# A factorised interaction kernel: all TensorE work in tiles of 64 rows by 32 columns

### Which function is being tuned?

```python
rows, cols = np.triu_indices(num_fields, k=1)
p = feat_emb[:, rows, :]
q = feat_emb[:, cols, :]
pij = jnp.einsum('bpe,dpe,bpd->bp', p, kernel, q)
return pij @ W.T + b
```

### What does the change do?

Every matmul of the loop becomes matmuls of 64 rows by 32 columns: a half of a unit is four of them (`half_terms`), side by side in the column strips of its half of the rows. A round of sums, and a part of y, is done on one half of the rows first (four matmuls), and on the other half later (four more), into the same PSUM bank; the second waits for the first (`sums_half_done`, `y_half_done`). `two_units` writes the order: one half of the round, then the two units' terms beginning on the other half of the rows, then the round's second half. Which half begins alternates. Each group has two such pairs of units: with the first goes a round of sums, with the second the second round of an in group or a part of y, if there is one. The places of the rounds (`VISITS`) and of y (`Y_AT`) change with it, the wait for the constants stands ahead of the first round of sums, and at the end the matmuls keep all 128 rows but 32 columns.

```diff
-VISITS = sorted((g + (3 if GROUPS[g][0] == "quad" else 1), [g]) for g in range(G))
-Y_AT = {5: [(0, 0), (0, 1)], 6: [(0, 2), (0, 3)], 8: [(1, 0), (1, 1)], 11: [(1, 2), (1, 3)]}
+VISITS = {g + (2 if kind == "in" else 4 if g + 1 in IN_GROUP else 3): g for g, (kind, a, u) in enumerate(GROUPS)}
+Y_AT = {27: (0, 0), 28: (0, 1), 29: (0, 2), 34: (0, 3), 35: (1, 0), 36: (1, 1), 37: (1, 2), 38: (1, 3)}
...
-            def unit_terms(t, g, i):
+            def half_terms(t, g, i, h, done):
...
-                if n >= TERM_RING:
+                if not done and n >= TERM_RING:
                     pe.wait_ge(products_ready, n - TERM_RING + 1)
-                for h in range(2):
-                    v, pr = (a, i // 2) if kind == "quad" else divmod(IN_UNITS[4 * a + i][h][0] // 2, 2)
-                    mm = pe.matmul(terms[n % TERM_RING][:, h, :], k_sb[64 * h:64 * h + 64, at:at + 128],
-                                   x_sb[64 * h:64 * h + 64, x_slot(t, v), pr, :], start=True, stop=True)
-                mm.then_inc(terms_ready, 1)
+                for q in range(4):
+                    mm = pe.matmul(terms[n % TERM_RING][32 * q:32 * q + 32, h, :],
+                                   k_sb[64 * h:64 * h + 64, at + 32 * q:at + 32 * q + 32],
+                                   x_sb[64 * h:64 * h + 64, x_slot(t, v), pr, :], start=True, stop=True,
+                                   tile_position=(64 * h, 32 * q), skip_group_check=True)
+                if done:
+                    mm.then_inc(terms_ready, 1)
...
+            def half_sums(t, g, c, h, second):
+                nonlocal rounds
+                if second:
+                    pe.wait_ge(sums_half_done, rounds)
+                elif c == 0:
+                    sum_wait(t, g)
+                mm = sum_rows(t, g, c, slice(64 * h, 64 * h + 64), 64 * h, not second)
+                if not second:
+                    mm.then_inc(sums_half_done, 1)
+                    rounds += 1
+                elif c == 1 or folded(t, g):
+                    mm.then_inc(groups_summed, 1)
...
+            def two_units(t, g, i, beside, h):
+                if beside:
+                    beside(h, False)
+                    half_terms(t, g, i, 1 - h, False)
+                    half_terms(t, g, i, h, True)
+                    half_terms(t, g, i + 1, 1 - h, False)
+                    half_terms(t, g, i + 1, h, True)
+                    beside(1 - h, True)
+                else:
+                    for j in range(i, i + 2):
+                        half_terms(t, g, j, 0, False)
+                        half_terms(t, g, j, 1, True)
...
             sum_group(last, 28)
-            for h in range(2):
-                pe.wait_ge(*((y_saved, 2 * last) if h == 0 else (products_ready, N * TILES - 2)))
-                for k in range(BANKS - 1):
-                    pe.wait_ge(sums_saved, BANKS * last + k + 1)
-                    y_part(h, k, (y_ps[:, :], terms[(N * TILES - 3) % TERM_RING][:, 0, :])[h])
+            pe.wait_ge(products_ready, N * TILES - 2)
+            for k in range(BANKS - 1):
+                y_part(1, k, last_y[1])
```

More of the change, by code:

```diff
@@ L8 @@
 from contextlib import ExitStack
+from functools import partial
 import concourse.bass as bass
@@ L255, in sum_group, with sum_wait @@
+                if done:
+                    mm.then_inc(terms_ready, 1)
+            def sum_wait(t, g):
+                s = SUM_ORDER.index(g)
+                if s % BANK_GROUPS == 0 and BANKS * t + s // BANK_GROUPS:
+                    pe.wait_ge(sums_saved, BANKS * t + s // BANK_GROUPS)
                 if folded(t, g):
[L256 to L259, removed]
+                    pe.wait_ge(folds_ready, FOLD_AT[t, g] + 1)
@@ L260, in sum_group @@
                 else:
                     pe.wait_ge(products_ready, N * t + GROUP * (g + 1))
[L262 to L268, removed]
@@ L285, in _, with sum_rows @@
-            pe.wait_ge(consts_landed, 32)
+            def sum_rows(t, g, c, rows, at, first):
+                s = SUM_ORDER.index(g)
+                r = 4 * (s % BANK_GROUPS)
+                slot = (G * t + g) % PRODUCT_RING
+                for q in range(4):
+                    kind = 0
+                    if folded(t, g):
+                        source = folds[rows, FOLD_AT[t, g] % FOLD_RING, q // 2, COLS * (q % 2):COLS * (q % 2) + COLS]
+                    elif GROUPS[g][0] == "quad":
+                        source = products[rows, slot, q // 2 * 2 + c, q % 2, :]
+                    else:
+                        source = products[rows, slot, q, c, :]
+                        kind = 1 + c
+                    mm = pe.matmul(sums[32 * q:32 * q + 32, :], sel_sb[rows, kind, 28 - r:60 - r], source,
+                                   start=s % BANK_GROUPS == 0 and c == 0 and first, stop=False,
+                                   tile_position=(at, 32 * q), skip_group_check=True)
+                return mm
@@ new lines, in sum_group, with half_y @@
+            def sum_group(t, g):
+                sum_wait(t, g)
+                for c in range(1 if folded(t, g) else 2):
+                    mm = sum_rows(t, g, c, slice(0, 128), 0, True)
+                mm.then_inc(groups_summed, 1)
+            def half_y(t, o, k, h, second):
+                nonlocal parts
+                if second:
+                    pe.wait_ge(y_half_done, parts)
+                else:
+                    if (o, k) == (0, 0):
+                        pe.wait_ge(w_landed, 16)
+                    if k == 0 and 2 * t + o:
+                        pe.wait_ge(y_saved, 2 * t + o)
+                    pe.wait_ge(sums_saved, BANKS * t + k + 1)
+                for q in range(4):
+                    mm = pe.matmul(y_ps[32 * q:32 * q + 32, :], wt_sb[64 * h:64 * h + 64, k, 128 * o + 32 * q:128 * o + 32 * q + 32],
+                                   pair_sums[64 * h:64 * h + 64, k, :], start=k == 0 and not second, stop=False,
+                                   tile_position=(64 * h, 32 * q), skip_group_check=True)
+                if not second:
+                    mm.then_inc(y_half_done, 1)
+                    parts += 1
+                elif k == BANKS - 1:
+                    mm.then_inc(y_ready, 1)
@@ L286, in _, with y_part @@
+            def y_part(o, k, to):
+                for q in range(4):
+                    mm = pe.matmul(to[32 * q:32 * q + 32], wt_sb[:, k, 128 * o + 32 * q:128 * o + 32 * q + 32],
+                                   pair_sums[:, k, :], start=k == 0, stop=False, tile_position=(0, 32 * q),
+                                   skip_group_check=True)
+                return mm
+            rounds = parts = 0
             for t in range(TILES):
@@ L310, in _ @@
             pe.wait_ge(sums_saved, BANKS * TILES)
-            for h in range(2):
-                y_part(h, BANKS - 1, (y_ps[:, :], terms[(N * TILES - 3) % TERM_RING][:, 0, :])[h]).then_inc(y_ready, 1)
+            for o in range(2):
+                y_part(o, BANKS - 1, last_y[o]).then_inc(y_ready, 1)
         @block.vector
```

67 lines of the change are left out of this document (27 added, 40 removed).

### What did one profiled run look like?

The page is one execution under the profiler, slowest core; times in us unless marked ns, Lnnn a source line. Parts: engine busy times, 40 slices in busy tenths (PEclk is TensorE's granted clock), DMA queues, the critical chain, the costliest instruction groups (busy, mean ns, idle before and its releaser), DMA issues.

```text
span 642.1 us, 7354 instructions
## 1 busy us (share of the span) xinstructions
PE 629.1 (98%) x3152; PEld 209.3 (33%) x3152; DVE 571.0 (89%) x496; ACT 16.1 (3%) x25; POOL 499.6 (78%) x114
## 2 busy tenths in 40 slices
PE   4999999999999999999999999999999999999997
PEld 2233333333333333333333333333333333333332
DVE  2998899989986889989997789998999687999890
ACT  0000000000000000000000000000000000000001
POOL 0978599879993769978996558995999475899670
PEclk9999999999999999999999999999999999999999
DMA  8992600162105240044302342006320505000000
GB/s 339 425 400 101 230 0 1 58 237 99 66 2 213 54 192 1 0 179 149 132 2 72 141 166 80 1 1 230 131 98 1 187 27 181 1 0 2 1 0 34
DMA packets 13424, 67.94 MB, mean 106 GB/s; under 512 B 1616, under 2 KB 1744, under 8 KB 11344
## 3 DMA queue, kind: packets, MB, share of 16 engines
q1 hardware_dynamic: 10368, 56.63, 23.8%
q10 hardware_dynamic: 3024, 10.84, 4.2%
HBM read 65.37 MB, written 2.10 MB: 105 GB/s over the span
## 4 chain that ended last, share of the span: by engine, by line
PE 98%; DMA 1%; ACT 0%; ACTq 0%; issue 0%
PE terms L240 72%; PE sums L251 21%; PE y_ps L272 4%; DMA bias_sb<-in_bias 1%; PE terms L272 0%; ACT y_sb L357 0%; ACT products L357 0%; ACT pair_sums L353 0%; ACTq L362 0%; ACTq L349 0%; ACTq L359 0%; ACTq L356 0%
## 5 line engine op out<-in xcount | busy, mean ns | idle before, releaser
L342 POOL TENSOR_TENSOR folds<-products 128x2048 f32<-128x2048 f32 x110 | 499.4, 4543 | 122.9 <-DVE products L332 117.3
L332 DVE TENSOR_TENSOR products<-terms,quad_x 128x1024 f32<-128x1024 f32 x448 | 515.7, 1217 | 50.5 <-PE terms L240 49.5
L240 PE MATMUL terms<-x_sb,k_sb 64*128 64x512 f32 x1984 | 472.8, 610 | 8.7 <-DMA bias_sb<-in_bias 8.5
L240 PEld LDWEIGHTS terms<-x_sb,k_sb 64*128 64x128 f32 x1984 | 173.8, 187 | 307.1 <-issue 164.0
L251 PE MATMUL sums<-folds,sel_sb 128*32 128x512 f32 x880 | 117.0, 604 | 0.0
L332 DVE TENSOR_TENSOR products<-terms,inner_x 128x1024 f32<-128x1024 f32 x48 | 55.4, 1217 | 5.8 <-PE terms L240 5.8
L251 PEld LDWEIGHTS sums<-folds,sel_sb 128*32 128x32 f32 x880 | 17.4, 107 | 83.2 <-issue 83.2
L272 PE MATMUL y_ps<-pair_sums,wt_sb 128*128 128x512 f32 x56 | 27.8, 618 | 0.7 <-ACT pair_sums L353 0.7
L251 PE MATMUL sums<-products,sel_sb 128*32 128x512 f32 x224 | 26.4, 593 | 0.0
L353 ACT COPY pair_sums<-sums 128x512 f32<-128x512 f32 x16 | 9.4, 585 | 475.9 <-PE sums L251 475.9
L272 PEld LDWEIGHTS y_ps<-pair_sums,wt_sb 128*128 128x128 f32 x56 | 9.5, 189 | 19.2 <-issue 17.6
## 6 DMA issues: line engine op xcount, KB each, us to landing
inner_x<-in_x_in SPq DMA_DIRECT2D x12, 2048.0 KB, 8.2
x_sb<-in_x SPq DMA_DIRECT2D x32, 512.0 KB, 7.7
quad_x<-in_x_quads SPq DMA_DIRECT2D x28, 512.0 KB, 3.3
k_sb<-in_k ACTq DMA_DIRECT2D x1, 1792.0 KB, 36.3
out_y<-y_sb ACTq DMA_DIRECT2D x7, 256.0 KB, 7.6
k_sb<-in_k ACTq DMA_DIRECT2D x1, 1536.0 KB, 29.2
k_sb<-in_k ACTq DMA_DIRECT2D x1, 1280.0 KB, 24.7
k_sb<-in_k ACTq DMA_DIRECT2D x4, 256.0 KB, 16.7
```

What stands on the lines that cost most here:

```text
L240: mm = pe.matmul(terms[n % TERM_RING][:, h, :], k_sb[64 * h:64 * h + 64, at:at + 128], x_sb[64 * h:64 * h + 64, x_slot(t, v), pr, :], star ...
L332: nc.vector.tensor_tensor(products[:, (G * t + g) % PRODUCT_RING, i], terms[n % TERM_RING][:, :, :], xi, ALU.mult).then_inc(products_ready, 1)
L342: nc.gpsimd.tensor_tensor(folds[:, f % FOLD_RING], z[:, :, 0, :], z[:, :, 1, :], ALU.add).then_inc(folds_ready, 1)
```

### How long did it take before?

| what | value |
|---|---|
| time, median of 3 runs | 643.54 us (643.53 to 644.35) |
| the profiled execution's own time | 644.43 us |
| span of its profile, first to last instruction | 642.1 us |
| TensorE busy | 629.1 us, 98% |
| VectorE busy | 571.0 us, 89% |
| GpSimd busy | 499.6 us, 78% |
| ScalarE busy | 16.1 us, 3% |
| granted TensorE clock | 1.0 of full speed |

### What happened to the run time?

Change in run time: -5.4%.

The change takes **609.37 us** (median of four runs, 608.96 to 609.68) where the kernel before, on the same chip, takes 643.71 (643.53 to 644.35): a ratio of 0.9464, with a 95% interval of 0.9448 to 0.9481. It is 34.3 us faster; 606 were forecast, in a range of 594 to 632. The profiled execution took 609.27 with a span of 607.4, and the granted clock was 1.0.

A forecast was written before the change was run, and what follows sets the result against it. TensorE, at 4.63 us a group, stood only 0.1 above VectorE and GpSimd at 4.53. Start 7.54 + 1.08, 85 x 4.53, 39 x 5.13, 0.09 and end 11.1 gave a 605.0 span, hence 606 us; range 594 to 632.

The forecast's parts named there:

- The slot: Two passes on TensorE, a unit's array time: 0.855 us with eight tiles running together and all loads hidden.
- Rival (a): Weight loads stay open with eight tiles: slot 0.905 us, 618 us in all, or 634 at 0.93; chance 0.14.
- Changes of tile: In TensorE's loop, 0.135 us lost changing to sums and 0.22 to terms each group; neither is paid any more.
- rival (c): A half of sums and a half of terms don't run together on TensorE: 724 us; chance 0.04.
- rival (b): Issuing 16 load and matmul pairs a slot bounds TensorE; from 0.059 us a pair the change loses; chance 0.10.
- The sums at the head of a group: TensorE's wait for the fold, now four units earlier, has 1.0 us of cover and costs nothing.
- The half that waits for the other half: A round's second half waits for its first, issued 1.7 us before; hidden by terms, no cost.
- The copy of a full bank of sums: Copy of 585 ns with two slots or more before the next bank's first round; no cost.
- Start and end: First matmul at 5.34 us, first product at 7.54, VectorE's first two steps 3.34, and 11.1 after its last product.
- the 39 six-slot groups: Loop groups with a second round or part of y, paced by TensorE: 5.13 us each, 200.1 in all.
- rival (d): VectorE alone bounds, TensorE's lead covering six-slot groups: 583 us; lone ones perhaps covered, up to 5 us; 0.06 with other times below 599.

The follow-up runs named there:

- the wide terms: The change with each half of a unit's terms as one 64x128 matmul, sums and y still in 64x32 halves: 784.11 us.
- the narrow terms: The kernel before with only its terms in 64x32 tiles, four a half, all else as before: 640.05 us.
- parts apart: The change with its parts of y in eight groups that don't stand in a run, alternation kept: 614.04 us.
- one counter: The change with one alternation counter for rounds and parts of y together instead of one for each: 607.97 us.
- fixed half: The change with the same half beginning, except for in groups' second rounds: 614.49 us; without its added wait 605.9, and with parts of y also spread 599.45.

### Why the prediction held, and where it missed

**The slot, trusted least.** 0.855 us with eight tiles at work held: passes of a half 0.43 us apart, the loads a pass ahead. Rival (a), open loads, at 618 to 634, is out.

**Changes of tile.** The 0.36 us a group is gone from the loop, and the wide terms and the narrow terms show that it goes only with one shape for all. That terms and sums share the array (against rival (c), 724) stands in the rows at 288.79 to 289.38.

**Issue.** Sixteen pairs of load and matmul went into each slot, 0.053 us for each, so rival (b), from 0.059 on, is out. By the Trainium skill, "TensorE: Matmul & The Clock Gate", section "Wait — 56ns, not 53.3ns?", about 62 ns per MATMUL would have been the bound if the sequencer's microcode decoded it; the trace, with some 54 ns for a pair through the runs of six-slot groups, excludes that case here and stays above the section's other figure, a floor near 25 ns.

**Waits.** The sums at the head of a group cost nothing: the plain groups run at VectorE's 4.53, and no wait of TensorE for folds stands in the trace; VectorE waits for GpSimd once, 0.3 us. The half that waits for the other half showed no cost either. The copy of a full bank of sums was put at nothing, and only the first one cost anything, some 0.7 us. A wait of TensorE (us in total, times, longest), and a group of ScalarE's instructions:

```profile
PE sums L277 <- ACT pair_sums L419: 0.5, 1, 0.5
```

```profile
L419 ACT ACT_TABLE_LOAD x1 | 1.3, 1283 | 55.4 <-PE sums L277 55.4
```

Ahead of its first copy ScalarE loads a table, 1.28 us from 55.43 on. So load and copy took 1.9 us and not the 585 ns that the prediction counted, the next round of sums waited 0.5 us for them, and the group of products in which VectorE then waited took 5.24 us where a plain one takes 4.53.

**Start and end.** Forecast 5.34, 7.54, 3.34 and 11.1; measured 5.41, 7.55, 3.22 and 10.9.

**What was mis-sized: the 39 six-slot groups.** "39 x 5.13 (200.1)" is the term that failed. By VectorE's starts the 39 took 201.8 us: the 12 in groups 5.13 each, as forecast, and the 27 with a part of y 5.20 on the mean. That is 1.8 of the 2.6 us; 0.7 is the first copy, and 0.3 a plain group in which VectorE waits for GpSimd. I had costed a slot as a slot, without asking on which half it stands. The mean of a group with a part of y, by how many of its two joins stand on the same half:

| joins on the same half | in runs | alone |
|---|---|---|
| one (the change; parts apart) | 5.20 us | 5.35 us |
| both (one counter) | 5.15 us | not tried |
| none (fixed half) | 5.08 us | 4.87 us |

So which half begins sets the cost; that is shown. My theory of how, that two slots in a row on one half cost the lead, fits the last row but not the first two, as twice as many such joins cost less. With it goes what I left open in rival (d), a partial cover of lone groups of up to 5 us: with alternation a lone in group takes 5.13, so none; without it a lone group with a part of y takes 4.87, and it is there.

What stays open: why one join on the same half costs more than both. The lone in groups of the change, at 5.13, have both there, lone parts with alternation, at 5.35, one. One counter with the parts apart wasn't tried.

### What carries over to other kernels?

Give every matmul of a stretch one tile shape, down to rows and columns, even if some are cut in four for it: small work then runs beside large work on a part of the array instead of emptying all of it twice. When a small piece of work is laid in halves beside a stream, try out which half begins: here the order moved a group with a lone piece from 5.35 to 4.87 us, and a spare lead covered part of a piece only where the same half always began and the piece stood alone or first in a run. And before a wait is added to change that order, price it where the work is densest: here the same wait cost nothing in plain groups and 0.7 us behind each in group.

### What did the runs show of the hardware?

- Tiles of 64 by 32 and of 64 by 128 don't run together even on separate halves of the rows: half a round beside wide terms had the array to itself for 0.99 us, and the kernel took 784 us where one shape took 609.
- Eight fp32 tiles of 64 rows by 32 columns keep up 16 load and matmul pairs in each 0.855 us or little more through a run of six-slot groups (96 pairs in 5.19 us on the mean, 31 us long); 32 in 3.64 us was the densest row before.
- Passes of tiles on different halves start out of the program's order: the second passes of the four sums at 289.65 start after the first passes of the terms at 289.38, which stand behind these sums in the program.
- The transfers of instructions grew with the matmul count, from 25 to 83 packets (0.41 to 1.36 MB), and show in no wait.
